# Two RWKV layers on one core: value rows spread over the partitions by transfers through DRAM in place of matmuls

## The chip, the core and the metric

The kernel runs on one core of one Trainium2 chip, as one launch. The metric is device microseconds for the whole program, the median over its runs. The engines are named as in the profile: PE (TensorE), DVE (VectorE), ACT (ScalarE), POOL (GpSimd) and SP (SyncE, which here only issues transfers). All five run their own instruction streams in order and meet at semaphores.

## What is computed

Two layers of the same kind follow each other over an input of 64 sequences, 64 tokens each, 256 channels, 32 heads of 8 channels. One layer, cut to what matters here:

```
xa  = layernorm(x);  sx = previous token's xa - xa
t   = tanh((xa + sx*maa_x) @ maa_w1)             # 5 x 32 ranks
xw, xk, xv, xr, xg = xa + sx*(maa_j + t_j @ maa_w2[j])   # j = w, k, v, r, g
w   = exp(-exp(time_decay + tanh(xw @ td_w1) @ td_w2))
r, k, v = xr @ Wr.T, xk @ Wk.T, xv @ Wv.T        # per head 8 channels
g   = silu(xg @ Wg.T)
per token, per head:  a   = k[i] * v[j]           # 8 x 8 outer product
                      out = sum_i r[i] * (u[i]*a[i,j] + s[i,j])
                      s   = a + w[i] * s          # the scan over the 64 tokens
x1  = x + (groupnorm(out) * gn_w + gn_b) * g @ Wo.T
xc  = layernorm(x1);  mix with the previous token -> xk2, xr2
x   = x1 + sigmoid(xr2 @ Wfr.T) * (relu(xk2 @ Wfk.T)**2 @ Wfv.T)
```

## The kernel before

**Tiling.** Eight sequences (512 tokens) make a tile, so a layer has 8 tiles, and the two layers have 16 items, n = 0 to 15. Channels lie on the partitions, in two halves h of 128. An item passes through a part a (norm, rank matmuls, the mixes, the projections k, v, r, g), a part b (the scan) and a part c (group norm, output projection, second norm, the feed-forward layer). The scan of an item has 16 steps, i = 8h + j: in step i the 128 partitions hold the 16 heads of half h times the 8 channels of k, and all of them need value channel j of their own head. DVE does the outer product in `b_outer` (L1105: a_in, four slots) and the scan in `b_scan` (L1120), ACT puts the initial state into a_in (`b_init`), POOL multiplies by r (`b_product`, L1004), and PE sums over the channels of k (`b_reduce`).

**How a value row reaches the partitions.** PE makes v in two matmuls for each half (`a_proj_v`). ACT copies it to v_sb and, rounded, to hi (`a_values`, L834 and L835); POOL subtracts the two into lo (`a_values_lo`, L989), so that hi + lo carry v exactly through matmuls of the rounded type. SP moves hi and lo into the tile v_stack by four transfers (`stack_v`, L337), which is waited for as a whole. Then `b_spread` multiplies a 0/1 matrix (kr, "spread", loaded as consts_r) with v_stack, and the row stands on all 128 partitions in the one PSUM bank bank_v. The bank is single, so `b_spread` i waits for `b_outer` i-1, and `b_outer` i for `b_spread` i. hi and lo also serve part a: the ranks t go through them into t_stack (`stack_t`, 24 transfers for each item), so that part a of the next item waits until stack_v has read them.

**What sets the order.** Parts of up to four items run interleaved. A round of the program holds the parts of four consecutive items; each engine but SP has a table of ticks (`plan_pe`, `plan_act`, `plan_pool`, `plan_dve`): within a round the steps run in the order of tick modulo 1440, and tick // 1440 says how many rounds behind the newest item a step belongs. `run_slots` writes out four rounds, loops over pairs of rounds, and writes out the last three. The ticks set an order alone; every step waits on semaphores for what it reads and for the buffer that it writes. SP's order is written out by hand, as a loop over s: load the next x, stack_t, the residual, the store of an item that is done, the row for part c, stack_v, the states. After the last item of layer 0 SP also loads the weights of layer 1 and waits there until each load has landed (L425, L438, L404, L412).

**Names to follow.** L445 is the helper that records nearly every matmul; L1072 is `a_mix` (the mixes, five times two halves), L983 POOL's share of them; L1170 to L1191 on DVE and the groups xk, c_two, c_one on PE and ACT are the feed-forward layer, which lives in one PSUM bank, bank_f. The tail of the item's part c, `c_gated_value` (L1186) and `c_output` (L1191), ends a round on DVE.

## Time and profile before

| | us |
|---|---|
| median of 3 runs (1060.55 to 1064.09) | 1062.71 |
| profiled execution, its own time | 1068.32 |
| profiled execution, span of its instructions | 1066.3 |
| PE / DVE / POOL / ACT busy | 909.2 / 863.8 / 697.2 / 525.2 |
| mean granted PE clock, share of full | 0.943 |

The profiled execution is 5.6 us above the median. The span falls into a beginning of about 170 us in which the rounds fill, a steady part from there to about 900 us, in which each item takes the same time but for the change of layers at 475 to 500 us, and an end of about 160 us in which the rounds empty. Busy shares over the whole span mix the three, so the views below are read by stretch. Matmuls are pipelined: a busy time of PE is not an occupied PE at its peak, and the durations of two DVE instructions in a row overlap by some 0.07 us.

### The profile page before, as it was taken

How to read it: one execution, taken by the hardware profiler on the slowest of the kernel's cores; microseconds unless marked ns; L12 is line 12 of the kernel's file. 1: busy time of each engine (PE TensorE's matmuls, PEld its weight loads, DVE VectorE, ACT ScalarE, POOL GpSimd, SP SyncE). 2: the span in 40 equal slices, each digit the busy share in tenths (PEclk: the TensorE clock that was granted, in tenths of full speed). 3: DMA queues.
4: the chain of work that ended last, by engine and by line, in shares of the span. 5: the costliest groups of instructions: out<-in, count | busy, mean ns of one | idle time of the engine just before them, and what ended most of it. 6: DMA issues, size and time to landing. Idle time of an engine off the chain costs nothing.

```text
span 1066.3 us, 15110 instructions
## 1 busy us (share of the span) xinstructions
PE 909.2 (85%) x3680; PEld 489.8 (46%) x3680; DVE 863.8 (81%) x1221; ACT 525.2 (49%) x1510; POOL 697.2 (65%) x681
## 2 busy tenths in 40 slices
PE   1688788989999999998999999999999999875555
PEld 1333334555545554545555555545454545433332
DVE  2268788989999999997999999999999999884212
ACT  4434255455555465655546565545565654423221
POOL 2357676676869686876868686969686877642101
PEclk9678898999999999999999999999999999996858
DMA  8130303222323122143222242323122131210000
...
DMA packets 64993, 68.42 MB, mean 64 GB/s; under 512 B 15416, under 2 KB 48696, under 8 KB 64704
## 3 DMA queue, kind: packets, MB, share of 16 engines
q1 hardware_dynamic: 64960, 68.06, 24.6%
q8 instruction: 11, 0.18, 0.1%
q14 instruction: 22, 0.18, 0.1%
...
## 4 chain that ended last, share of the span: by engine, by line
PE 44%; issue 16%; DVE 14%; ACT 8%; DMA 7%; POOL 7%; SPq 4%; DVEq 1%; ACTq 0%; POOLq 0%
PE bank L445 43%; DVE S L1120 3%; DVE a_in L1105 3%; DMA v_stack<-lo 3%; SPq L337 3%; POOL rS L1004 2%; DVE xk L1170 2%; ACT xhat L729 2%; DMA states<-state 2%; POOL rstd_c L953 1%; DMA rS<-weights 1%; DVE bank L1186 1%; DVE xf L1072 1%; POOL xf L983 1%; ACT xk L906 1%
## 5 line engine op out<-in xcount | busy, mean ns | idle before, releaser
L1004 POOL TENSOR_TENSOR rS<-S,r_sb 128x512 f32<-128x512 f32 x256 | 322.6, 1275 | 50.2 <-DVE S L1120 38.8
L1120 DVE TENSOR_TENSOR_SCAN S<-bank,a_in 128x512 f32<-128x512 f32 x256 | 308.3, 1210 | 0.4 <-ACT bank L819 0.4
L445 PE MATMUL bank<-xf,wa 128*128 128x512 f32 x576 | 281.6, 622 | 8.4 <-POOL xf L983 7.1
L983 POOL TENSOR_TENSOR xf<-xf,xa 128x512 f32<-128x512 f32 x160 | 187.4, 1181 | 74.6 <-DVE xf L1072 74.5
L1105 DVE TENSOR_TENSOR a_in<-bank,k_sb 128x504 f32<-128x504 f32 x256 | 171.5, 670 | 37.9 <-PE bank L445 29.4
L445 PE MATMUL bank<-v_stack,kr 128*128 128x512 f32 x256 | 150.1, 586 | 40.5 <-DVE a_in L1105 28.8
L445 PEld LDWEIGHTS bank<-xf,wa 128*128 128x128 f32 x576 | 109.1, 196 | 122.6 <-issue 104.6
L1072 DVE TENSOR_TENSOR xf<-bank,sx 128x512 f32<-128x512 f32 x160 | 107.5, 681 | 41.8 <-PE bank L445 41.3
L445 PE MATMUL bank<-t_stack,w 98*128 98x512 f32 x160 | 89.3, 581 | 14.2 <-DMA t_stack<-lo 9.2
L445 PEld LDWEIGHTS bank<-v_stack,kr 128*128 128x128 f32 x256 | 49.9, 195 | 84.6 <-DVE a_in L1105 56.3
L1008 POOL TENSOR_TENSOR c_one<-c_one 128x512 f32<-128x512 f32 x32 | 33.3, 1039 | 75.8 <-ACT c_one L900 75.8
L445 PE MATMUL bank<-wc,o_sb 128*128 128x256 f32 x256 | 71.0, 427 | 5.0 <-DVE o_sb L1158 3.3
L445 PE MATMUL bank<-xk,wc 128*128 128x512 f32 x128 | 66.6, 645 | 9.8 <-DVE xk L1170 8.2
L445 PE MATMUL bank<-rS,kc 128*32 128x512 f32 x512 | 69.4, 615 | 0.0
L445 PE MATMUL bank<-wc,c_one 128*128 128x256 f32 x256 | 61.9, 384 | 8.7 <-DVE x L1191 4.6
L900 ACT ACTIVATE c_one<-bank 128x512 f32<-128x512 f32 x32 | 19.1, 597 | 96.6 <-PE bank L445 96.6
L445 PE MATMUL bank<-wc,c_two 128*128 128x256 f32 x256 | 62.5, 388 | 3.2 <-ACT xk L906 1.7
L445 PEld LDWEIGHTS bank<-wc,o_sb 128*128 128x128 f32 x256 | 53.6, 215 | 23.3 <-DVE o_sb L1158 12.0
L840 ACT COPY r_sb<-bank 128x512 f32<-128x512 f32 x32 | 18.4, 576 | 85.8 <-PE bank L445 85.7
L906 ACT ACTIVATE xk<-bank 128x512 f32<-128x512 f32 x32 | 19.1, 597 | 84.2 <-PE bank L445 84.2
L445 PEld LDWEIGHTS bank<-t_stack,w 98*128 98x128 f32 x160 | 31.6, 198 | 62.1 <-issue 44.0
L950 POOL TENSOR_TENSOR veps_c<-sums_c,eps_c 128x4 f32<-128x4 f32 x16 | 3.2, 201 | 86.8 <-ACT unused L744 86.8
...
## 6 DMA issues: line engine op xcount, KB each, us to landing
t_stack<-hi SPq DMA_DIRECT2D x128, 64.0 KB, 2.0
v_stack<-hi SPq DMA_DIRECT2D x32, 256.0 KB, 3.7
v_stack<-lo SPq DMA_DIRECT2D x32, 256.0 KB, 4.9
x_in<-x SPq DMA_DIRECT2D x8, 512.0 KB, 4.7
x<-x SPq DMA_DIRECT2D x8, 512.0 KB, 3.7
...
layer_out<-x SPq DMA_DIRECT2D x8, 512.0 KB, 2.9
x_in<-layer_out SPq DMA_DIRECT2D x8, 512.0 KB, 4.4
```

The lines of the kernel that those rows point to most:

```text
L337: sp.dma_start(words(v_stack[64 * part:64 * part + 64, pp:4:2, :]), words(src[64 * pp:64 * pp + 64, :, :])).then_inc(v_stacked, 16)
L445: return pe.matmul(o, l, r, start=start, stop=stop, skip_group_check=True)
L729: act.activation(dst[:, q, :], src[:, q, :], ACT.Identity, bias=shift[:, q:q + 1], scale=rs[:, q:q + 1]).then_inc(done, 1)
L900: act.activation(kk[:, h, :], bank_f[:, :], ACT.Relu).then_inc(c_relu, 1)
L906: act.activation(rr[:, 2 * b:2 * b + 2, :], bank_f[:, :].rearrange("p (q c) -> p q c", c=C), ACT.Tanh, scale=0.5).then_inc(c_rr, 1)
L983: pool.tensor_tensor(o, o, xa[:, h, :, 1:], ALU.add).then_inc(a_xf, 1)
L1004: pool.tensor_tensor(rS[:, i % 8, :], S[:, i % 4, :], r_sb[:, c, i // HS, :], ALU.mult).then_inc(b_rS, 1)
L1008: pool.tensor_tensor(kk[:, h, :], kk[:, h, :], kk[:, h, :], ALU.mult).then_inc(c_kk, 1)
L1072: dve.tensor_tensor(xf[:, f % 2, h, :], in_bank_a[f"{MIX_NAMES[f]}{h}"][:, :], sx[:, h, :], ALU.mult)\
L1105: dve.tensor_tensor(cut(a_in[:, i % 4, :], 1), cut(bank_v[:, :], 0), cut(k_sb[:, c, h, :], 0), ALU.mult).then_inc(b_a, 1)
L1120: dve.tensor_tensor_scan(S[:, i % 4, :], bank_w[:, :], a_in[:, i % 4, :], 0.0, ALU.mult, ALU.add).then_inc(b_S, 1)
L1170: dve.scalar_tensor_tensor(xk2[:, h, :].rearrange("p (b t) -> p b t", t=SEQ), c_two[:, h, :].rearrange("p (b t) -> p b t", t=SEQ), C_("mix ...
```

## The change

- **The spread.** `b_spread`, the matrix kr with its load and its copy, v_stack and bank_v go. For each half, `keep_v` writes v_sb to a DRAM tensor (256 KB). For each step, `widen_v` reads the 16 rows that the step needs, each eight times, into one of four slots of v_wide (256 KB written). Each slot has a semaphore of its own.
- **The outer product.** The freed bank is now bank_k: ACT copies the half of k there (`b_keys`, two for each item), and `b_outer` reads k from it and v from the slot. It waits for the slot's transfer where it waited for `b_spread`.
- **The halves.** `a_values` no longer writes hi, `a_values_lo` is gone from POOL, and hi and lo have one half instead of two. The ranks of the next item wait for `stack_t` alone.
- **SP.** It gets a table too, `plan_sp`. The sixteen `widen_v` stand among the loads and stacks of other items, not in the order of i throughout, and the waits for the weights of layer 1 are steps of their own, apart from the loads that they wait for.
- **All tables** have new numbers, those of PE, ACT, POOL and DVE too, and the first round's extra steps (`opening_act`, `opening_dve`) have another order.

```diff
-T_DMAS, G_DMAS, V_DMAS = 6, 3 * BLK, 4
+T_DMAS, G_DMAS = 6, 3 * BLK
...
+    v_dram = nc.dram_tensor("v_kept", [2, HALVES, P, TOK], F32, kind="Internal").ap()
...
-        hi = sb("hi", [P, HALVES, TOK], F32R)
-        lo = sb("lo", [P, HALVES, TOK], F32R)
+        hi = sb("hi", [P, TOK], F32R)
+        lo = sb("lo", [P, TOK], F32R)
-        v_stack = sb("v_stack", [P, 4, TOK], F32R)
+        v_wide = sb("v_wide", [P, 4, TOK], F32R)
-        kr = sb("kr", [P, COLS_R["total"]], F32R)
...
+        def run_flat(eng, plan):
+
+            for s in range(ITEMS + 4):
+                for tick, step, *which in sorted(plan, key=lambda row: row[0] % TICKS):
+                    n = s - tick // TICKS
+                    if 0 <= n < ITEMS:
+                        step(n, n % 2, *which)
...
-            def stack_v(n):
-
-                sp.wait_ge(b_v, count(n - 1, STEPS, STEPS))
-                for part, src, made in ((0, hi, a_vhi), (1, lo, a_vlo)):
-                    sp.wait_ge(made, count(n, 2, 2))
-                    for pp in range(2):
-                        sp.dma_start(words(v_stack[64 * part:64 * part + 64, pp:4:2, :]),
-                                     words(src[64 * pp:64 * pp + 64, :, :])).then_inc(v_stacked, 16)
...
+            def keep_v(n, c, h):
+
+                sp.wait_ge(b_a, count(n - 2, STEPS, STEPS))
+                sp.wait_ge(a_v, count(n, 2, h + 1))
+                sp.dma_start(v_dram[c, h], v_sb[:, h, :]).then_inc(v_kept[h], 16)
+
+            def widen_v(n, c, i):
+
+                h, j = divmod(i, HS)
+                jq, jj = divmod(j, 4)
+                row = 32 * jj + HPH * jq
+                sp.wait_ge(v_kept[h], count(n, 16, 16))
+                if i >= 4:
+                    sp.wait_ge(b_a, count(n, STEPS, i - 3))
+                else:
+                    sp.wait_ge(b_a, count(n - 1, STEPS, STEPS - 3 + i))
+                src = v_dram[c, h, row:row + HPH, :].unsqueeze(1).to_broadcast([HPH, HS, TOK])
+                sp.dma_start(words(v_wide[:, i % 4, :]), src).then_inc(v_in[i % 4], 16)
...
+            plan_sp = (
+                (1081, next_x), (2361, switch_front), (2559, next_t, 0), (2628, next_t, 1), (2723, next_g),
...
+            run_flat(sp, plan_sp)
...
-                m = 2 * (jj % 2) + jq
-                mm(bank_v[:, :], R_("spread", m), v_stack[:, 2 * h + jj // 2, :]).then_inc(b_v, 1)
...
                 act.copy(v_sb[:, h, :], in_bank_a[f"v{h}"][:, :]).then_inc(a_v, 1)
-                act.copy(hi[:, h, :], in_bank_a[f"v{h}"][:, :]).then_inc(a_vhi, 1)
+
+            def b_keys(n, c, h):
+                act.wait_ge(a_k, count(n, 2, h + 1))
+                if h == 0:
+                    act.wait_ge(b_a, count(n - 1, STEPS, STEPS))
+                else:
+                    act.wait_ge(b_a, count(n, STEPS, HS))
+                act.copy(bank_k[:, :], k_sb[:, c, h, :]).then_inc(b_k, 1)
...
-            opening_act = ((428, decay2_hi), (536, rank2_hi), (977, rank2_l1_hi), (1205, constants_r),)
+            opening_act = ((491, decay2_hi), (972, rank2_hi), (1181, rank2_l1_hi),)
...
-                pool.tensor_tensor(lo[:, h, :], v_sb[:, h, :], hi[:, h, :].bitcast(F32), ALU.subtract).then_inc(a_vlo, 1)
...
-                dve.wait_ge(b_v, count(n, STEPS, i + 1))
+                if i % HS == 0:
+                    dve.wait_ge(b_k, count(n, 2, h + 1))
+                dve.wait_ge(v_in[i % 4], count(n, 64, 16 * (i // 4 + 1)))
...
-                dve.tensor_tensor(cut(a_in[:, i % 4, :], 1), cut(bank_v[:, :], 0), cut(k_sb[:, c, h, :], 0),
-                                  ALU.mult).then_inc(b_a, 1)
+                dve.tensor_tensor(cut(a_in[:, i % 4, :], 1), cut(bank_k[:, :], 0),
+                                  cut(v_wide[:, i % 4, :].bitcast(F32), 0), ALU.mult).then_inc(b_a, 1)
```

SP, from the store of the first finished item on, before: v_stack rows are `stack_v`, in brackets stand the semaphores waited for (b_a counts `b_outer`, a_thi and a_tlo are the ranks, c_out the end of part c).

```order
L342 DMA x<-x 128x4x256 [waits stored]
L350 DMA layer_out<-x 128x4x256 [waits c_out]
L346 DMA row_c<-state 128x16 [waits c_prev]
L337 DMA v_stack<-hi 64x2x512 [waits a_vhi,b_v]
L337 DMA v_stack<-hi 64x2x512
L337 DMA v_stack<-lo 64x2x512 [waits a_vlo]
L337 DMA v_stack<-lo 64x2x512
L297 DMA states<-state 128x144 [waits b_s0]
L293 DMA x_in<-x 128x4x256 [waits a_xhat,stored]
L302 DMA row_a<-state 128x8 [waits a_prev]
L302 DMA row_a<-state 128x8
```

SP, the same stretch of a round after: v_kept rows are `keep_v`, v_wide rows `widen_v`.

```order
L355 DMA v_wide<-v_kept 128x1x512 [waits b_a,v_kept1]
L355 DMA v_wide<-v_kept 128x1x512 [waits b_a,v_kept0] x7
L342 DMA v_kept<-v_sb 128x512 [waits a_v,b_a]
L365 DMA row_c<-state 128x16 [waits c_prev]
L355 DMA v_wide<-v_kept 128x1x512 [waits b_a,v_kept0]
L299 DMA x_in<-x 128x4x256 [waits a_xhat]
L308 DMA row_a<-state 128x8 [waits a_prev]
L308 DMA row_a<-state 128x8
L319 DMA t_stack<-hi 32x512 [waits a_thi,a_m]
L320 DMA t_stack<-hi 32x512
L319 DMA t_stack<-hi 32x512
L320 DMA t_stack<-hi 32x512
```

Where four transfers stood together behind one wait, nine now stand in three places, seven of them behind the first `keep_v`; the load of x and the stack of the ranks come after the seventh `widen_v` and its successor.

DVE, from the first `b_outer` of an item, before (a_in rows are `b_outer`, S rows `b_scan`, xx, ruk and x steps of other parts).

```order
L1105 TENSOR_TENSOR a_in<-bank,k_sb 128x8x63 [waits b_S,b_v,a_k]
L1079 SCALAR_TENSOR_TENSOR ruk<-bank,wa,k_sb 128x512 [waits a_r,a_ds,a_k]
L1105 TENSOR_TENSOR a_in<-bank,k_sb 128x8x63 [waits b_S,b_v]
L1120 SCALAR_TENSOR_TENSOR S<-bank,a_in 128x512 [waits b_s0,b_a,b_rS,b_w,wd_ready]
L1164 SCALAR_TENSOR_TENSOR x<-bank,x 128x512 [waits c_wo,res_loaded]
L1105 TENSOR_TENSOR a_in<-bank,k_sb 128x8x63 [waits b_S,b_v]
L1036 SCALAR_TENSOR_TENSOR xx<-sx,wa,xa 128x512 [waits a_sx,a_T]
L1036 SCALAR_TENSOR_TENSOR xx<-sx,wa,xa 128x512 [waits a_sx]
L1120 SCALAR_TENSOR_TENSOR S<-bank,a_in 128x512 [waits b_rS,b_s0,b_a]
L1105 TENSOR_TENSOR a_in<-bank,k_sb 128x8x63 [waits b_S,b_v]
L1079 SCALAR_TENSOR_TENSOR ruk<-bank,wa,k_sb 128x512 [waits a_r,a_ds,a_k]
```

DVE, from the first `b_outer` of an item, after; v_in0 to v_in3 are the four slots.

```order
L1146 TENSOR_TENSOR a_in<-bank,v_wide 128x8x63 [waits b_S,v_in0,b_k]
L1146 TENSOR_TENSOR a_in<-bank,v_wide 128x8x63 [waits b_S,v_in1]
L1205 SCALAR_TENSOR_TENSOR x<-bank,x 128x512 [waits c_wo,res_loaded]
L1076 SCALAR_TENSOR_TENSOR xx<-sx,wa,xa 128x512 [waits a_sx,a_T]
L1076 SCALAR_TENSOR_TENSOR xx<-sx,wa,xa 128x512 [waits a_sx]
L1146 TENSOR_TENSOR a_in<-bank,v_wide 128x8x63 [waits b_S,v_in2]
L1161 SCALAR_TENSOR_TENSOR S<-bank,a_in 128x512 [waits b_s0,b_a,b_rS,b_w,wd_ready]
L1120 SCALAR_TENSOR_TENSOR ruk<-bank,wa,k_sb 128x512 [waits a_r,a_ds,a_k]
L1146 TENSOR_TENSOR a_in<-bank,v_wide 128x8x63 [waits b_S,v_in3]
L1146 TENSOR_TENSOR a_in<-bank,v_wide 128x8x63 [waits b_S,v_in0]
L1161 SCALAR_TENSOR_TENSOR S<-bank,a_in 128x512 [waits b_rS,b_s0,b_a] x2
```

The first five `b_outer` of an item now stand closer together, the fifth (v_in0 again) right behind the fourth, and `b_scan` comes later.

PE, the feed-forward layer in a round before (xk, c_two are its matmuls, ruk and rS those of other parts).

```order
L445 MATMUL bank<-xk,wc 128x512 [waits c_xc,c_xk]
L445 MATMUL bank<-xk,wc 128x512
L445 MATMUL bank<-ruk,kc 128x512 [waits a_tlo,a_ruk]
L445 MATMUL bank<-xk,wc 128x512 [waits c_relu,c_xc,c_xk]
L445 MATMUL bank<-xk,wc 128x512
L445 MATMUL bank<-ruk,kc 128x512 [waits a_gate_done,a_ruk]
L445 MATMUL bank<-v_stack,kr 128x512 [waits b_a]
L445 MATMUL bank<-wc,c_two 128x256 [waits c_relu,c_xr]
L445 MATMUL bank<-wc,c_two 128x256 x3
L445 MATMUL bank<-v_stack,kr 128x512 [waits b_a]
L445 MATMUL bank<-rS,kc 32x512 [waits b_y,b_rS]
L445 MATMUL bank<-rS,kc 32x512 x3
```

PE, the same after.

```order
L505 MATMUL bank<-xk,wc 128x512 [waits c_xc,c_xk]
L505 MATMUL bank<-xk,wc 128x512
L505 MATMUL bank<-ruk,kc 128x512 [waits a_tlo,a_ruk]
L505 MATMUL bank<-xk,wc 128x512 [waits c_relu,c_xc,c_xk]
L505 MATMUL bank<-xk,wc 128x512
L505 MATMUL bank<-ruk,kc 128x512 [waits a_gate_done,a_ruk]
L505 MATMUL bank<-wc,c_two 128x256 [waits c_relu,c_xr]
L505 MATMUL bank<-wc,c_two 128x256 x3
L505 MATMUL bank<-t_stack,w 128x512 [waits t_wk_stacked,w2_ready,a_gate_done,wa_valid,a_tlo]
L505 MATMUL bank<-t_stack,w 128x512 [waits a_bonus,a_tlo]
L505 MATMUL bank<-t_stack,w 128x512 [waits a_bonus]
L505 MATMUL bank<-wc,c_two 128x256 [waits c_rr,c_xr]
```

The `b_spread` rows between the matmuls of the feed-forward layer are gone, and three rank matmuls (t_stack) stand before the second gate matmul.

## Rows read from the trace of the kernel before

**Rows 1.** Stretches of 50 us: length, busy us (instructions) of each engine, clock, DMA.

```profile
300.00:350.00 50.00, 46.98 (x195) 26.85 (x194) 47.00 (x68) 27.40 (x83) 38.69 (x36) 1.00 0.29 74
...
800.00:850.00 50.00, 47.03 (x196) 25.27 (x194) 47.33 (x69) 30.96 (x92) 37.22 (x37) 1.00 0.23 58
...
900.00:950.00 50.00, 42.16 (x152) 23.00 (x151) 42.30 (x58) 19.68 (x57) 32.40 (x30) 0.97 0.14 34
```

**Rows 2.** Chain that ended last, 536 to 606 us: start us, us, what.

```profile
536.27 10.93 PE bank L445 x39
...
568.88 0.65 SPq L337
...
570.97 4.95 DMA v_stack<-lo
...
576.05 0.51 PE bank L445
...
592.86 10.94 PE bank L445 x39
```

**Rows 3.** DVE groups, 250 to 850 us: busy us, mean ns, idle before, releaser.

```profile
L1120 DVE TENSOR_TENSOR_SCAN S<-bank,a_in 128x512 f32<-128x512 f32 x169 | 203.6, 1210 | 0.0
L1105 DVE TENSOR_TENSOR a_in<-bank,k_sb 128x504 f32<-128x504 f32 x168 | 112.5, 670 | 11.4 <-PE bank L445 10.9
L1072 DVE TENSOR_TENSOR xf<-bank,sx 128x512 f32<-128x512 f32 x108 | 72.6, 681 | 14.0 <-PE bank L445 13.7
```

**Rows 4.** The same view, whole span: PE, POOL, ACT on the value path.

```profile
L445 PE MATMUL bank<-v_stack,kr 128*128 128x512 f32 x256 | 150.1, 586 | 40.5 <-DVE a_in L1105 28.8 <-DMA v_stack<-lo 6.2 <-issue 5.5
...
L989 POOL TENSOR_TENSOR lo<-v_sb,hi 128x512 fp32r<-128x512 f32 x32 | 40.9, 1278 | 13.6 <-ACT hi L835 13.6
...
L835 ACT CAST hi<-bank 128x512 fp32r<-128x512 f32 x32 | 19.0, 592 | 0.0
```

**Rows 5.** DMA view: packets, MB, share; issues with count, KB, us to landing.

```profile
q1 hardware_dynamic: 64960, 68.06, 24.6%
...
v_stack<-lo SPq DMA_DIRECT2D x32, 256.0 KB, 4.9
...
x<-x SPq DMA_DIRECT2D x8, 512.0 KB, 3.7
...
layer_out<-x SPq DMA_DIRECT2D x8, 512.0 KB, 2.9
```

**Rows 6.** Tile v_stack: SP's issue in ns (min/median/max), us to landing.

```profile
L337 SPq DMA_DIRECT2D v_stack<-hi x32: 619/641/696, 55.8 to 909.1; - x32
...
DMA to landing us min/median/max: 3.3/4.4/6.5
```

**Rows 7.** Chain of work, 0 to 180 us: a_values of items 0 and 1.

```profile
54.58 0.58 ACT v_sb L834
...
105.82 0.59 ACT v_sb L834
```

**Rows 8.** DVE in time order, 40 to 125 us: first b_outer, items 0, 1.

```profile
63.88 0.68 DVE L1105 TENSOR_TENSOR a_in<-bank,k_sb 128x504 f32<-128x504 f32 x1 [7.78 <-issue]
...
114.69 0.68 DVE L1105 TENSOR_TENSOR a_in<-bank,k_sb 128x504 f32<-128x504 f32 x1 [4.11 <-PE bank L445]
```

**Rows 9.** Costliest groups on DVE, 60 to 250 us.

```profile
L1105 DVE TENSOR_TENSOR a_in<-bank,k_sb 128x504 f32<-128x504 f32 x55 | 36.9, 671 | 21.4 <-PE bank L445 13.5 <-issue 7.8
L1072 DVE TENSOR_TENSOR xf<-bank,sx 128x512 f32<-128x512 f32 x30 | 20.3, 681 | 7.1 <-PE bank L445 7.0
```

**Rows 10.** Busy time in stretches of 10 us, at the change of layers.

```profile
480.00:490.00 10.00, 7.08 (x29) 4.54 (x28) 5.68 (x8) 1.19 (x2) 4.97 (x5) 0.87 0.50 127
```

**Rows 11.** Busy time in stretches of 5 us, where the granted clock falls.

```profile
225.00:230.00 5.00, 3.65 (x16) 2.28 (x14) 3.99 (x5) 1.40 (x3) 5.00 (x5) 1.00 1.03 251
230.00:235.00 5.00, 3.81 (x9) 2.88 (x10) 3.15 (x4) 3.82 (x15) 2.17 (x3) 0.66 0.02 7
```

**Rows 12.** Costliest groups on DVE, 850 to 1066 us.

```profile
L1105 DVE TENSOR_TENSOR a_in<-bank,k_sb 128x504 f32<-128x504 f32 x33 | 22.1, 669 | 5.0 <-PE bank L445 5.0
```

More of the change, by code:

```diff
@@ L167, in build @@
         raw_w2 = [raw[0:RANK2_ROWS, layer * RANK2_COLS:(layer + 1) * RANK2_COLS] for layer in range(LAYERS)]
[L168 removed]
         raw_wd = S[:, :, :].rearrange("p s t -> p (s t)")
[L170 removed]
+        other = v_wide[:, :, :].rearrange("p f t -> p (f t)")
         w2_other, wd_other = other[0:RANK2_ROWS, :RANK2_COLS], other[:, RANK2_COLS:RANK2_COLS + 2 * C]
         bank = [ctx.enter_context(nc.psum_tensor(f"bank{i}", [P, TOK], F32)) for i in range(8)]
[L173 removed]
+        bank_a, bank_n, bank_f, bank_k, bank_w, bank_y = bank[0:3], bank[3], bank[4], bank[5], bank[6], bank[7]
         def cols(t, table, name, i=0, n=None):
@@ new lines, in next_t, with next_g, next_states, next_residual @@
+            def next_t(n, c, pair):
+                if n >= 1:
+                    stack_t(n, c, pair)
+            def next_g(n, c):
+                if n >= 1:
+                    stack_g(n, c)
+            def next_states(n, c):
+                if n >= 1:
+                    load_states(n, c)
+            def next_residual(n, c):
+                if n >= 1:
+                    load_residual(n, c)
+            def next_row_c(n, c):
+                if n >= 1:
+                    load_row_c(n, c)
@@ new lines, in _ @@
+            plan_sp = (
+                (1081, next_x), (2361, switch_front), (2559, next_t, 0), (2628, next_t, 1), (2723, next_g),
+                (2904, next_states), (3192, keep_v, 0), (3401, front_valid), (3649, keep_v, 1), (3978, switch_rest),
+                (4108, switch_proj), (4150, rest_valid), (4490, proj_valid), (4598, next_residual),
+                (5235, next_row_c), (5278, switch_norm), (5607, norm_valid), (6262, switch_ffn), (6794, ffn_valid),
+                (7130, store),
+                *at(widen_v, 3440, 3441, 3488, 3475, 3550, 3489, 3889, 3562, 4044, 4038, 4104, 4128, 4309, 4394, 4572, 4747),
+            )
@@ L1208, in _ @@
+                *at(b_scan, 2477, 2561, 2565, 2572, 2694, 2725, 2782, 2783, 2860, 2866, 3197, 3275, 3428, 3654, 3703, 3710),
             )
@@ L1290, in constants @@
     put("ident", 0, np.eye(P, dtype=np.float32))
-    for m in range(4):
-        row = ch % 64
-        put("spread", m, ((row[:, None] // HPH == m) & (row[:, None] % HPH == head[None])).astype(np.float32))
     for jq in range(2):
@@ L1308, in constants @@
             put("rstd", 4 * h + q, m)
-    return out, out_r, out_v
+    return out, out_v
 def kernel(**inputs):
```

318 lines of the change are left out of this document (149 added, 169 removed).

## The prediction

> **What bounds the kernel now.** I read the stretches of equal length first, since the whole span mixes a beginning, a steady part and an end. In the steady part DVE is busy 47.0 to 47.3 of 50 us and PE 47.0, at a granted clock of 1.00 [rows 1]. An item takes 56.6 us there: the feed-forward section on PE stands in the chain at 536.27 us and again at 592.86 us [rows 2]. So DVE works 0.943 x 56.6 = 53.4 us for each item and stands 3.2 us. PE's busy time counts pipelined matmuls, so its 47.0 is an upper bound of its load. DVE's instructions are neither fewer nor shorter afterwards: the floor of an item is 53.4 us, and over the steady part no more than some 3 us of each item can be won.
>
> The chain of waits says who holds DVE up. One turn of it is PE's feed-forward section (10.9 us and on), DVE, ACT, PE's projections, then from 568.88 to 576.05 us SP's four transfers of `stack_v`, the last landing after 4.95 us, and `b_spread` [rows 2]: 7.2 us of 56.6 in which the chain only moves value rows. The groups on DVE from 250 to 850 us, 10.6 items, give the price: `b_outer` stood 11.4 us, nearly all for PE (the spread), and the mixes of L1072 14.0 us, for PE too; `b_scan` stood for nothing [rows 3].
>
> **The change part by part.** The sum is made on the span of the profiled execution, 1066.3 us; the median is 3.6 us lower, and I subtract from the median.
>
> *Spread matmuls.* 16 for each item at 0.586 us, 150 us of PE in all [rows 4]; that is their pipelined duration, so PE loses at most 9.4 us for each item. PE's share of the time is worth nothing by itself: what counts is who waited. The 11.4 us of `b_outer` go whole, 1.08 us for each item [rows 3]. Of the 14.0 us of L1072, 4.3 are the change of layers (below); of the other 9.7 some go, because spread matmuls stand between the matmuls that the mixes wait for, and some stay, because the mixes wait for chains over ACT too. The ends are 0 and 9.7; no row lies nearer to either, and I take the middle, 4.9.
>
> *New waits of `b_outer`.* No row shows a DRAM to SBUF transfer of 256 KB of this form. Its bounds: 512 KB of x land 3.7 us after their issue, and v_stack's 256 KB after 3.3 to 6.5 us, 4.4 in the middle, when four are issued in a row [rows 5, 6]. I take 3.7, since a `widen_v` seldom has more than one before it. Writing 256 KB out I take at 2.5 us, a little under the 2.9 of 512 KB [rows 5]. The tightest place is the fifth `b_outer`: SP issues `widen_v` 5 (behind `b_outer` 1) ahead of `widen_v` 4. From the end of `b_outer` 1 that is 0.1 us to wake SP (an estimate), 0.64 to issue the first [rows 6] and 3.7 to land: 4.4 us. On DVE there lie six short instructions and one scan between; at 0.67 and 1.21 us [rows 3] that is 5.2 us. So it just fits; each microsecond of landing over 4.5 would cost DVE a microsecond for each item. I take 0.4 us for each item, from 0 to 1.5, 4.2 us from 250 to 850. The other places have more room. `widen_v` 8 and 9 stand behind the first stack of the next ranks, but have the feed-forward layer's DVE work before they are needed; `widen_v` 12 stands behind the store, which waits for the end of part c at the end of DVE's round, and then has several short DVE instructions and two scans of room. SP's own load: 16 issues of 0.64 us [rows 6] and two more, less four, so some 9 us more for each item, on a queue that is idle half the time.
>
> *The bank of k.* Two copies of about 0.59 us on ACT replace the two of hi at 0.592 [rows 4]: even on ACT. `b_outer` 0 and 8 wait for them, and each refill can start only when the last `b_outer` of the half before is done. The DVE work in between (three or more short instructions and two scans) hides 0.6 us; were it not there, two refills would cost 1.2 us for each item. Taken at 0.
>
> *The halves.* POOL loses two times 1.278 us for each item [rows 4], off the chain, since POOL is busy under 80% in the steady part [rows 1]. 0.
>
> *Transfers.* 18 of 256 KB for each item in place of 4: 59 MB more on 68, whose packets took 24.6% of the engines' time [rows 5]; by that rate 262 us more work for 260 GB/s gives a share near 46%. They delay the ranks' stack by up to 1 us each, which waits for nothing on DVE's side; taken at 0, and in the upper bound with the landing.
>
> The Trainium skill, page "DMA: Bandwidth & Descriptors", section "Rules for kernel authors", speaks against broadcasts: an outermost step of zero with c copies keeps a transfer on at most c engines. Here the 16 rows stand outermost and the eight copies inside, so by that rule all 16 engines work and the landing above stands; were the copies outermost, eight engines would need twice the transfer time. No run here shows it yet.
>
> *The change of layers.* From 480 to 490 us DVE is busy 5.7 of 10 us [rows 10], against 9.4 in the steady part: 3.7 lost while SP waited for weights with the next x and ranks queued behind. These waits now come after the next item's transfers. I take 3.5 off, from 0 to 4.5.
>
> *The beginning.* The value rows of item 0 were copied by 55.16 us and of item 1 by 106.41 [rows 7]; the first `b_outer` came at 63.88 and 114.69 [rows 8], 8.7 and 8.3 us later. Now it is 2.5 for writing out, 3.7 for `widen_v` and some 0.5 for two issues' wake: 6.7. That takes 2.0 and 1.6 us off where the chain stands on it. From 60 to 250 us `b_outer` stood 21.4 us in all, 7.8 of it and 4.1 for these two [rows 8, 9]; of the other 9.5 I take 7, since DVE isn't full there and another chain takes over sooner. Of L1072's 7.1 I take half again, 3.5. Less 0.4 us of new waits for four items, 1.6. Sum 2.0 + 1.6 + 7 + 3.5 - 1.6 = 12.5 (from 5 to 18).
>
> *The end.* `b_outer` stood 5.0 us [rows 12], before a part c that the change leaves alone. 0, from 0 to 5 off.
>
> Sum: steady 11.4 + 4.9 - 4.2 = 12.1, layers 3.5, beginning 12.5: 28 us. 1062.7 - 28 = **1034.7**. The favourable ends give 11.4 + 9.7 + 4.5 + 18 + 5 = 49, so 1014; the poor ends 11.4 + 0 - 15.9 + 0 + 5 = 0.5, so 1062.
>
> **The rivals.**
>
> *The clock takes it back (no change).* PE has 9.4 us less to do in an item. From 225 to 230 us PE was busy 3.65 of 5 us, then the clock stood at 0.66 (so partly on the lower of its two levels, 1.2 GHz), and DVE was busy 3.15 of 5, against 4.7 in the steady part: one such fall costs 1.5 us [rows 11]. With 47 - 8.3 = 38.7 of 50 us busy, PE is at 77%, about the 73% ahead of that fall. One or two falls for each of 14 items cost 21 to 42 us: 1056 to 1077, 1062 at 1.3 each. Against it: from 900 to 950 us PE was at 84% and the clock at 0.97 [rows 1], and the matmuls at half speed would raise PE's busy share again. The Trainium skill, page "TensorE: Matmul & The Clock Gate", Part 1, states the direction: the gate opens by recent activity, and an engine that idles is slowed. By that rule, this rival holds wherever PE's gaps gather; the trace agrees at 230 us.
>
> *SP holds the slots back (slower).* A wait on SP holds all that is behind it, and the landing may be nearer to the 6.5 us of v_stack's slowest [rows 6], since a queue at 46% also carries 512 KB and 1 MB loads. At the fifth `b_outer` a landing of L costs L - 4.5 for each item; at 6.5 that is 2.0 x 16 = 32 us, less the 0.4 already counted (6), 26: the gain is gone. That is the point from which it decides. At 8 us: 24 more, 1087. For it: the four slots and SP's order leave only that room. Against it: 512 KB from DRAM land in 3.7.
>
> *The new tables don't matter or the waits move on (better).* If DVE loses nearly all its standing time, up to 3.2 x 14 = 45 in the steady part and 20 around it: 1000.
>
> **How the numbers follow.** 0.3% of 1062.7 is 3.2 us, about what a measurement can tell from no change. Forecast (1014 to 1052): 0.62. Better than its favourable end: 0.05. The clock (1052 to 1077, most of it near 1062): 0.18, of which 0.06 faster by over 0.3%, 0.08 within and 0.04 slower. SP (1066 to 1100): 0.15, of which 0.02 within. Faster 0.73, within 0.10, slower 0.17. The range leaves 0.05 below and 0.16 above: 1012 to 1066.
>
> **What would show it.** Right: `b_outer` stands under 0.5 us for each item, on transfers of v_wide if at all; the time from one feed-forward section to the next is 54.5 to 55.5 us; DVE at 48.5 of 50; no wait on weights at 480 us; first `b_outer` near 60 us. Wrong: `b_outer` waiting for v_wide by microseconds at the fifth step (SP); a clock under 0.95 in the steady stretches with waits for PE (clock); or DVE busy as before, so that other waits took the place of the spread's.

## The result, and the profile after

The changed kernel takes 1047.8 us (median of 4 runs, 1046.38 to 1048.52), the kernel before 1061.6 beside it (1056.84 to 1064.09): ratio 0.987, 95% interval 0.984 to 0.991 (here and below, the kernel's median over that of the kernel before, run beside it). Forecast were 1034.7 and a range of 1012 to 1066: the sign holds, the gain is half of what was forecast. The spans of the profiled executions are 1046.7 and 1066.3 us, 19.6 us apart; before's lies 4.7 us above its median, after's 1.1 us below, so the medians differ by 13.8. The other 5.8 us belong to these two executions and not to the change.

The new path does what was said of it. After's transfers (queue with packets, MB, share; issues with count, KB, median us to landing; they answer to [rows 5]):

```profile
q1 hardware_dynamic: 97072, 126.53, 42.6%
...
v_wide<-v_kept SPq DMA_DIRECT2D x256, 256.0 KB, 3.6
...
v_kept<-v_sb SPq DMA_DIRECT2D x32, 256.0 KB, 2.7
```

And after's groups on DVE from 250 to 850 us (busy us, mean ns, idle before), where `b_outer` is L1146 and the mixes L1113, to lay beside [rows 3]:

```profile
L1146 DVE TENSOR_TENSOR a_in<-bank,v_wide 128x504 f32<-128x504 f32 x166 | 109.8, 672 | 0.3 <-DMA v_wide<-v_kept 0.3
L1113 DVE TENSOR_TENSOR xf<-bank,sx 128x512 f32<-128x512 f32 x104 | 68.5, 684 | 15.7 <-PE bank L505 15.1
...
L1227 DVE SCALAR_TENSOR_TENSOR bank<-xk,bank 128x512 f32<-128x512 f32 x20 | 13.9, 696 | 8.9 <-PE bank L505 8.9
```

`b_outer` stands for nothing (11.4 us before). But the mixes stand as long for PE as they did (15.1 us; 13.7 before), and DVE is later for PE elsewhere too. Where the time went is read from the ends of the items. Each row is the first `c_output` of an item on DVE (start us, us). Before, the outputs of items 0, 6 and 12:

```profile
204.27 0.68 DVE L1191 SCALAR_TENSOR_TENSOR x<-bank,x 128x512 f32<-128x512 f32 x1
...
551.30 0.68 DVE L1191 SCALAR_TENSOR_TENSOR x<-bank,x 128x512 f32<-128x512 f32 x1
...
890.88 0.68 DVE L1191 SCALAR_TENSOR_TENSOR x<-bank,x 128x512 f32<-128x512 f32 x1
```

After, the same items:

```profile
181.11 0.68 DVE L1232 SCALAR_TENSOR_TENSOR x<-bank,x 128x512 f32<-128x512 f32 x1
...
528.16 0.68 DVE L1232 SCALAR_TENSOR_TENSOR x<-bank,x 128x512 f32<-128x512 f32 x1
...
877.01 0.68 DVE L1232 SCALAR_TENSOR_TENSOR x<-bank,x 128x512 f32<-128x512 f32 x1
```

| stretch (to the end of) | before | after | difference | forecast |
|---|---|---|---|---|
| the beginning (item 0) | 204.3 | 181.1 | -23.2 | -12.5 |
| four items (4) | 229.4 | 232.2 | +2.8 | with the next but one |
| change of layers (6) | 117.6 | 114.9 | -2.7 | -3.5 |
| six items (12) | 339.6 | 348.8 | +9.2 | -12.1 with the four |
| the end (span) | 175.4 | 169.7 | -5.7 | 0 |

An item takes 339.6 / 6 = 56.6 us before and 348.8 / 6 = 58.1 after. The forecast had 54.5 to 55.5. So the steady part, where much of the gain was to come, lost 1.5 us for each item; the gain is that of the beginning and the end. Before's items in the steady part are of one length (56.4 to 56.7 us), so the 5.8 us probably lie in the beginning or the end; of the 23.2 and 5.7 us some 23 would then be the change's. Which of the two stretches holds them isn't known.

The stretches of 5 us show a beat that before doesn't have (length, busy us of PE, PEld, DVE, ACT, POOL, clock, DMA share, GB/s). After, in one item:

```profile
300.00:305.00 5.00, 4.61 (x33) 1.72 (x31) 4.17 (x6) 2.42 (x8) 4.13 (x7) 1.00 0.23 80
305.00:310.00 5.00, 3.49 (x7) 2.21 (x8) 4.91 (x11) 3.07 (x8) 4.19 (x4) 0.66 1.01 255
310.00:315.00 5.00, 4.62 (x13) 2.06 (x12) 3.95 (x8) 2.21 (x7) 1.85 (x3) 1.00 0.15 46
```

The granted clock falls once in each item but one. PE in order of time at that place (idle before, and its releaser, in brackets), and a stretch of 1 us in it:

```profile
304.10 0.51 PE L505 MATMUL bank<-t_stack,w 98*128 98x512 f32 x1
306.51 2.08 PE L505 MATMUL bank<-th_parts,wd 128*128 128x512 f32 x4 [1.90 <-DVE th_parts L1096]
308.38 4.31 PE L505 MATMUL bank<-xf,wa 128*128 128x512 f32 x8
...
307.00:308.00 1.00, 1.00 (x4) 0.71 (x4) 1.00 (x3) 0.26 (x2) 1.00 (x1) 0.50 0.93 313
```

PE stands 1.90 us for `th_parts`; the clock is 0.50 from 307 to 309 us, its lower level of 1.2 GHz, and 1.00 again from 310. This wait from 250 to 850 us, before and after (us in total, places, longest):

```profile
PE bank L445 <- DVE th_parts L1055: 1.6, 7, 0.2
...
PE bank L505 <- DVE th_parts L1096: 18.2, 10, 2.0
```

The one item without a fall is the one behind the change of layers. There the wait is shorter, and the clock stays up:

```profile
480.96 1.17 PE L505 MATMUL bank<-th_parts,wd 128*128 128x512 f32 x4 [1.00 <-DVE th_parts L1096]
...
481.00:486.00 5.00, 5.00 (x14) 2.41 (x14) 4.97 (x11) 3.87 (x12) 3.96 (x4) 1.00 0.95 269
```

That item takes 55.6 us, 2.5 less than those around it: 0.9 less of waiting, and the matmuls behind the wait take 1.6 less (1.17 and 3.66 us in place of 2.08 and 4.31). In the whole trace, eleven waits of 1.9 us at this place each have a fall behind them, and three of 1.0 us have none.

What holds `th_parts` up stands on ACT:

```profile
302.93 0.37 ACT L926 ACTIVATE v_eps<-bank,eps_t 128x128 f32<-128x128 f32 x1 [2.48 <-PE bank L505]
303.19 0.59 ACT L844 ACTIVATE bank<-bank 128x512 f32<-128x512 f32 x1
303.87 0.59 ACT L849 CAST th_parts<-bank 128x512 fp32r<-128x512 f32 x1
```

and on DVE:

```profile
303.42 1.12 DVE L1174 TENSOR_SCALAR root<-v_eps 128x128 int32<-128x128 int32 x1 [0.55 <-ACT v_eps L926]
304.46 0.67 DVE L1146 TENSOR_TENSOR a_in<-bank,v_wide 128x504 f32<-128x504 f32 x1
305.06 0.67 DVE L1113 TENSOR_TENSOR xf<-bank,sx 128x512 f32<-128x512 f32 x1
305.76 0.69 DVE L1096 TENSOR_TENSOR th_parts<-bank,th_parts 64x512 fp32r<-64x512 f32 x1
```

The new numbers put `v_eps`, which waits 2.48 us for the variance of another item, ahead of the decay's tanh (L844) and copy (L849); DVE's low part (L1096) stands behind the root's seed (L1174), a `b_outer` and a mix. How long the seed takes decides between the two waits. In the item behind the change of layers it finds POOL at rest:

```profile
478.67 0.23 DVE L1174 TENSOR_SCALAR root<-v_eps 128x128 int32<-128x128 int32 x1 [0.45 <-ACT v_eps L926]
```

So it is in all three items with a wait of 1.0 us. In the eleven with 1.9 us it starts beside POOL's product, takes 1.10 to 1.17 us and ends 0.08 us behind it: these 0.9 us are the difference of the waits. The tables show the order: on ACT `a_decay_tanh` was at 1768 and `c_var_eps` at 4876, 328 and 556 in the slot of 1440; now they are at 1838 and 4664, 398 and 344. On DVE the low part and the seed were at 13 and 141 and are now at 158 and 55.

### The profile page after: what moved, and what is told of

Its sections match the earlier page's. It is cut to its first block, busy times and chain, and to the rows that moved or that the text cites. A ratio compares the mean times of both kernels' runs of the same rounds, so it can differ in the third digit from the quotient of the medians.

```text
span 1046.7 us, 14949 instructions
## 1 busy us (share of the span) xinstructions
PE 855.5 (82%) x3424; PEld 436.9 (42%) x3424; DVE 858.5 (82%) x1221; ACT 522.3 (50%) x1509; POOL 657.1 (63%) x649
## 3 DMA queue, kind: packets, MB, share of 16 engines
q1 hardware_dynamic: 97072, 126.53, 42.6%
## 4 chain that ended last, share of the span: by engine, by line
PE 58%; issue 12%; ACT 10%; DVE 10%; POOL 5%; DMA 2%; SPq 1%; ACTq 1%; DVEq 0%; POOLq 0%
PE bank L505 55%; ACT c_one L774 2%; ACT unused L781 2%; DVE a_in L1146 2%; POOL c_two L1025 2%; PE bank L717 1%; POOL xf L1031 1%; ACT xc L947 1%; POOL rS L1045 1%; PE bank L516 1%; DMA rS<-weights 1%; DVE xk L1211 1%; DVE S L1161 1%; DVE xf L1113 1%; DVE gate L1132 1%
## 5 line engine op out<-in xcount | busy, mean ns | idle before, releaser
L505 PE MATMUL bank<-xf,wa 128*128 128x512 f32 x576 | 291.2, 635 | 15.6 <-ACT k_sb L873 6.0
L1146 DVE TENSOR_TENSOR a_in<-bank,v_wide 128x504 f32<-128x504 f32 x256 | 169.3, 672 | 2.2 <-DMA v_wide<-v_kept 2.2
L1113 DVE TENSOR_TENSOR xf<-bank,sx 128x512 f32<-128x512 f32 x160 | 105.2, 684 | 38.6 <-PE bank L505 37.8
L505 PE MATMUL bank<-t_stack,w 98*128 98x512 f32 x160 | 84.7, 579 | 13.8 <-DMA t_stack<-lo 10.7
L505 PE MATMUL bank<-xk,wc 128*128 128x512 f32 x128 | 68.2, 658 | 13.8 <-DVE xk L1211 12.2
L505 PE MATMUL bank<-wc,o_sb 128*128 128x256 f32 x256 | 65.3, 400 | 15.6 <-DVE x L1205 13.8
L1025 POOL TENSOR_TENSOR c_two<-xc 128x512 f32<-128x512 f32 x32 | 35.5, 1108 | 60.1 <-ACT xc L947 60.1
L505 PEld LDWEIGHTS bank<-wc,c_one 128*128 128x128 f32 x256 | 46.0, 189 | 39.9 <-issue 34.9
L505 PEld LDWEIGHTS bank<-wc,o_sb 128*128 128x128 f32 x256 | 47.9, 197 | 30.9 <-DVE x L1205 20.5
L1227 DVE SCALAR_TENSOR_TENSOR bank<-xk,bank 128x512 f32<-128x512 f32 x32 | 22.3, 696 | 46.8 <-PE bank L505 46.8
L505 PEld LDWEIGHTS bank<-wc,c_two 128*128 128x128 f32 x256 | 46.1, 189 | 29.2 <-issue 24.2
L879 ACT COPY v_sb<-bank 128x512 f32<-128x512 f32 x32 | 18.7, 585 | 68.2 <-PE bank L505 68.2
```

The costliest lines, as they stand in the source:

```text
L505: return pe.matmul(o, l, r, start=start, stop=stop, skip_group_check=True)
L1025: pool.tensor_tensor(c_two[:, h, :].rearrange("p (b t) -> p b t", t=SEQ), xc[:, h, :, :SEQ], xc[:, h, :, 1:], ALU.subtract).then_inc(c_sx, 1)
L1113: dve.tensor_tensor(xf[:, f % 2, h, :], in_bank_a[f"{MIX_NAMES[f]}{h}"][:, :], sx[:, h, :], ALU.mult)\
L1146: dve.tensor_tensor(cut(a_in[:, i % 4, :], 1), cut(bank_k[:, :], 0), cut(v_wide[:, i % 4, :].bitcast(F32), 0), ALU.mult).then_inc(b_a, 1)
L1227: dve.scalar_tensor_tensor(value, rr[:, 2 * b:2 * b + 2, :], 1.0, value, ALU.add, ALU.mult).then_inc(c_tmp, 1)
```

## The experiments

Theory: the value path is free, and the steady part is lost to this one chain, half of it as PE's wait and half through the clock. Rivals: the transfers (the DMA engines are busy 1.01 in the same 5 us), the path itself (landing, copies of k), SP's order, and the new numbers as a whole. A kernel's row from 250 to 850 us (busy us, clock) is the view that compares them; this is after's:

```profile
250.00:850.00 600.00, 535.85 (x2215) 277.19 (x2214) 551.29 (x788) 331.44 (x965) 424.29 (x414) 0.97 0.47 132
```

**PE kept at work.** In `a_decay2`, ahead of the wait for `th_parts`:

```diff
+                    pe.wait_ge(c_out, count(n - 3, 2, 2))
+                    for _ in range(3):
+                        mm(bank_f[:, :], ident, kc[:, 0:TOK])
                     pe.wait_ge(a_thp, count(n, 2, 2))
```

> The changed kernel with three more matmuls of 512 columns on PE (constants by constants, into the bank of the feed-forward layer while it is free, result unused) ahead of PE's wait for th_parts. In the changed kernel PE stands about 1.8 us there in each item and the granted clock is then 0.50 for some 3 us; three matmuls take 1.4 us. Theory, the clock: the half speed is what lengthens the item from 56.6 us to 58.1; with PE busy the clock stays at 1.00, the item takes about 56.6 us and the time falls by some 1.5 us for each of 12 items, to about 1030. Rival, the order: the wait for th_parts itself is what costs, and the half speed is hidden; the clock stays at 1.00 but the time remains at 1045 to 1050. Rival, the transfers (their engines are all busy in the same 6 us): neither changes, 1048.

1038.5 us, ratio 0.979 (0.976 to 0.981). PE in order of time, and the row from 250 to 850 us:

```profile
304.24 0.50 PE L505 MATMUL bank<-t_stack,w 98*128 98x512 f32 x1
304.57 2.74 PE L505 MATMUL bank<-kc 128*128 128x512 f32 x6
306.75 1.49 PE L505 MATMUL bank<-th_parts,wd 128*128 128x512 f32 x4
308.08 3.59 PE L505 MATMUL bank<-xf,wa 128*128 128x512 f32 x8
```

```profile
250.00:850.00 600.00, 553.17 (x2324) 285.90 (x2323) 561.66 (x802) 339.15 (x993) 429.61 (x421) 1.00 0.48 135
```

The matmuls of `th_parts` start no sooner than in the changed kernel (2.51 us behind the last `t_stack` matmul ahead of them, which starts at 304.24; there 2.41 behind 304.10), and still the item is shorter, 56.8 us: those that follow take 1.49 and 3.59 us in place of 2.08 and 4.31. More work on PE made the kernel 9.3 us faster. The fillers took 2.74 us, not the 1.4 that I expected. The clock is 1.3 us of each item; the transfers, which are the same, are out as the cause. The 9.3 us are less than the 18 expected: the beginning is 2.6 us longer, and the item behind the change of layers, which had no fall to lose, 1.3.

**The decay's chain moved forward**, whole, and its two parts alone:

```diff
-(1838, a_decay_tanh), (1868, a_decay_hi)     # ACT: whole, and ACT alone
+(1780, a_decay_tanh), (1782, a_decay_hi)
-(1598, a_decay_lo)                           # DVE
+(1490, a_decay_lo)                           # whole; DVE alone: 1500
```

> The changed kernel with the decay's chain moved forward: on ACT tanh and the copy of th_parts ahead of v_eps, on DVE the low part of th_parts ahead of the root's seed; nothing else. PE's wait for th_parts (1.8 us for each item) should fall under 0.3 us. Theory, the clock: without that gap the clock stays at 1.00, so the item loses both the wait and the half speed, at most 3.4 us for each item, down to DVE's 53.5 us of work: 54.5 to 55.5 us for an item, 1005 to 1020 in all. Rival, the order alone: the wait goes (1.8 us for each item), the half speed never cost anything: 56.3 us for an item, about 1025. Rival, the transfers or SP: the item stays at 58 us and another wait takes the place, 1048.

1023.5 us, ratio 0.965 (0.962 to 0.968); 55.7 us for an item, clock 1.00, and no wait of PE for the low part of `th_parts` is left among the larger ones. DVE there:

```profile
300.45 0.69 DVE L1096 TENSOR_TENSOR th_parts<-bank,th_parts 64x512 fp32r<-64x512 f32 x1 [0.60 <-ACT th_parts L849]
301.17 0.35 DVE L1174 TENSOR_SCALAR root<-v_eps 128x128 int32<-128x128 int32 x1
```

The 2.4 us that the item lost are 1.3 for the clock, as above, and 1.1 for the wait itself; the theory had asked for up to 3.4. The rest of the wait moved on: PE now stands for a mix, between the two pairs of `th_parts` matmuls, with the clock at 1.00:

```profile
PE bank L505 <- DVE xf L1113: 8.0, 10, 0.8
```

> The changed kernel with ACT's part alone moved: tanh and the copy of th_parts ahead of v_eps; DVE is as in the changed kernel, the low part behind root's seed, b_outer and a mix, and the seed waits for v_eps, which is now later. Theory: the low part comes no sooner, PE's wait stays at about 1.9 us or grows and the clock falls in each item as before: 58.1 us for an item or a little more, 1046 to 1052. Rival, ACT's place alone is what held th_parts up: PE's wait falls under 1 us and the time to 1023 to 1036.

1046.1 us, ratio 0.983 (0.977 to 0.989). From 250 to 850 us PE still waits:

```profile
PE bank L505 <- DVE th_parts L1096: 18.7, 10, 1.9
```

ACT's part alone changes nothing, since DVE's low part is still behind the seed.

> The changed kernel with one instruction moved: on DVE the low part of th_parts stands right behind the root's seed, ahead of one b_outer and one mix; ACT is as in the changed kernel. PE's wait there should fall from 1.9 us to about 0.7. Theory, the clock falls behind a long wait of PE and costs beside the wait: the clock stays at 1.00, the item loses 1.2 us of wait and 1.2 us of half speed, 55.7 us, about 1023 as with the whole chain moved. Rival, each microsecond of the wait costs alike and the clock still falls: 56.9 us for an item, 1036.

1036.8 us, ratio 0.974 (0.968 to 0.980): the rival's time, but not for its reason. Nine items of twelve have no fall and take 56.4 us; the three with one are the last two, at 58.1, and that of the change of layers, at 59.4. PE in order of time, in an item of 56.4 and in one of 58.1:

```profile
643.26 0.73 PE L505 MATMUL bank<-th_parts,wd 128*128 128x512 f32 x2 [0.71 <-DVE th_parts L1096]
644.57 0.73 PE L505 MATMUL bank<-th_parts,wd 128*128 128x512 f32 x2 [0.58 <-DVE xf L1113]
645.36 3.70 PE L505 MATMUL bank<-xf,wa 128*128 128x512 f32 x8
...
756.06 0.73 PE L505 MATMUL bank<-th_parts,wd 128*128 128x512 f32 x2 [0.71 <-DVE th_parts L1096]
757.37 0.73 PE L505 MATMUL bank<-th_parts,wd 128*128 128x512 f32 x2 [0.57 <-DVE xf L1113]
758.16 5.40 PE L505 MATMUL bank<-xf,wa 128*128 128x512 f32 x8
...
760.00:765.00 5.00, 4.63 (x10) 1.82 (x9) 3.68 (x8) 2.36 (x7) 2.55 (x3) 0.80 0.32 85
```

The same two waits stand ahead; behind one pair the clock stays at 1.00 and the eight matmuls take 3.70 us, behind the other it falls and they take 5.40. That is the price of one fall within one kernel: 1.7 us on PE, 58.1 - 56.4 = 1.7 in the item. Why it falls in some items and not in others stays open.

**The copies of k.** b_outer reads k from SBUF, in the new numbers and in the old:

```diff
-cut(bank_k[:, :], 0),
+cut(k_sb[:, c, h, :], 0),      # and no b_keys on ACT
```

> The changed kernel without the two copies of k to the bank: b_outer reads k from k_sb in SBUF, as before the change, and v_wide from SBUF too. Theory of the prediction: the copies cost nothing on ACT, so their absence saves nothing, and b_outer keeps its 0.67 us: 1048. Rival, the bank is there for DVE: with both operands in SBUF an instruction of 512 columns takes longer; the residual, which reads a bank, took 0.69 us and the feed-forward's mix, which reads SBUF alone, 0.75, so 0.05 us for each of 16 in an item, 0.8 us an item, 1048 + 11 = 1059 where DVE is the bound, and less where PE is. Second rival, ACT's 1.2 us for each item had been on the chain: faster, near 1040.

1106.2 us, ratio 1.043 (1.037 to 1.049): far over both. Its group on DVE, 250 to 850 us:

```profile
L1146 DVE TENSOR_TENSOR a_in<-k_sb,v_wide 128x504 f32<-128x504 f32 x156 | 140.7, 912 | 0.0
```

0.912 us in place of 0.672. Of the 116 instructions that stand alone in the view in time order, the 31 with POOL at rest took 0.67 us in the mean, the 58 with POOL busy all through 1.08, the longest 1.71; in the changed kernel none took over 0.68. The Trainium skill, page "SBUF — State Buffer", section "Who interferes with whom", says that a DVE instruction with two inputs in SBUF contends with a GpSimd instruction that reads SBUF; the trace agrees, and with one input in a bank it doesn't happen. So the bank is what the copies buy: 0.24 x 16 = 3.8 us of DVE for each item, and the items are 61.7 us in the mean, 3.7 longer than in the changed kernel.

The old numbers of PE, ACT, POOL and DVE with the new path, with and without the copies:

> The changed kernel's value path and SP plan, but PE, ACT, POOL and DVE run in the numbers of the kernel before, without the spread and the halves; the two copies of k stand behind the first copy of values and ahead of the eighth starting state. Theory, the new numbers give the gain back: the path costs nothing, PE does not stand before the second decay matmuls, the clock stays at 1.00, the item takes 54.5 to 56 us, 1025 to 1040. Rival, the path costs (widening, its waits, the copies of k): the item is at 58 us or more, 1048 and up. Third case: SP's order fits these numbers badly and b_outer waits for v_wide by microseconds, above 1060; then the run says nothing of the path.

1147.4 us, ratio 1.083 (1.080 to 1.087). ACT's largest wait from 250 to 850 us is that of the copies, for `b_outer`:

```profile
ACT bank L887 <- DVE a_in L1147: 113.0, 19, 7.8
```

> The kernel in the old numbers with the new value path, which took 1147 us, without the copies of k: b_outer reads k_sb. There ACT stood 10.7 us for each item in front of these copies, waiting for the last b_outer that reads the bank. Theory: it is that wait alone that made it slow; without it ACT doesn't stand, and the time is near the kernel before, 1030 to 1065, b_outer longer by 0.05 us at most. Rival: SP's order, made for the other numbers, holds v_wide back; then b_outer waits for v_wide by microseconds for each item and the time remains above 1100.

1144.8 us, ratio 1.079 (1.072 to 1.085). That wait is gone, and `b_outer` takes longer still:

```profile
L1147 DVE TENSOR_TENSOR a_in<-k_sb,v_wide 128x504 f32<-128x504 f32 x149 | 165.2, 1109 | 3.2 <-DMA v_wide<-v_kept 3.2
```

So these two don't tell the path from the numbers: the first pays for the place of the copies, the second 0.44 x 16 = 7 us for each item to POOL. What the new path costs in the old numbers stays open; that it waits 3 to 4 us in 600 for v_wide is all they show of SP.

**SP's order.** The waits for the new weights right behind their loads; then the loads and waits ahead of the next item's ranks:

```diff
-(3401, front_valid) (4150, rest_valid) (4490, proj_valid) (5607, norm_valid) (6794, ffn_valid)
+(2362, front_valid) (4109, rest_valid) (4110, proj_valid) (5279, norm_valid) (6263, ffn_valid)
```

> The changed kernel, but each wait of SP for the weights of the second layer stands right behind their load again, as in the kernel before; nothing else is moved. Theory of the prediction: the later place of these waits saves 3.5 us at the change of layers, so 1051 here, with a gap of DVE of some 3 to 4 us near 470 to 490 us. Rival: the gain there comes from elsewhere, 1048; or more than 3.5, since SP now also carries 16 widening transfers behind such a wait: 1053 to 1060.

1046.2 us, ratio 0.985 (0.982 to 0.987): no loss. The place of the waits behind the ranks is worth nothing.

```diff
-(4108, switch_proj), (4150, rest_valid), (4490, proj_valid)
+(3980, switch_proj), (3981, rest_valid), (3982, proj_valid)     # next_t of the next item: 3999
```

> The changed kernel, but at the change of layers SP loads the rest and the projections of the second layer's weights and waits for both ahead of the next item's ranks, as in the kernel before. Theory: it is this place, with the ranks queued behind the end of part a, that cost the kernel before 4.6 us there (an item of 61.2 us among those of 56.6); here the item at 470 us takes 61 to 63 in place of 59.3 and the time is 1050 to 1052. Rival: what the change won there does not hang on SP's order: 1046 to 1048, as with the waits right behind the loads.

1049.6 us, ratio 0.991 (0.988 to 0.994). The item at 470 us takes 63.8 us, 4.5 more, on a wait for the ranks that the changed kernel doesn't have there (PE, 400 to 560 us), and on a fall of the clock behind it (0.50 from 465 to 470 us):

```profile
PE bank L505 <- DMA t_stack<-lo: 3.6, 1, 3.6
```

Of the total only 1.8 us is seen, and the beginning of this run was 2.0 us shorter. Before, that item was 61.2 us among those of 56.6, and PE stood 2.9 us for the same ranks. So what the change won at the change of layers is that the ranks go ahead of the loads.

**The form of the broadcast.**

```diff
-v_dram[c, h, row:row + HPH, :].unsqueeze(1).to_broadcast([HPH, HS, TOK])
+v_dram[c, h, row:row + HPH, :].unsqueeze(0).to_broadcast([HS, HPH, TOK])
```

> The changed kernel with the widening written so that the eight copies are the outer dimension and the 16 rows the inner one; the rows then land in other partitions, so the output is not the reference's, and bytes and instructions are the same. The Trainium skill, page DMA: Bandwidth & Descriptors, section Rules for kernel authors, says that an outermost step of zero with c copies keeps a transfer on at most c engines, so 8 of 16 here. By that rule the landing of v_wide, 3.6 us in the middle, goes to 5 us and more, and b_outer begins to wait for v_wide: with 6 us some 1.5 us for each item at the fifth of 16, up to 1068. Rival, the engines are shared out otherwise: landing 3.6, 1048. Third case: the landing doubles and DVE has more room than the prediction gave it, 1048 to 1052.

1059.1 us, ratio 1.000 (0.997 to 1.003). Stretches of 1 us with widening transfers alone (clock, DMA share, GB/s), after and then this kernel:

```profile
320.00:321.00 1.00, 1.00 0.92 258
...
324.00:325.00 1.00, 1.00 1.01 307
```

```profile
329.00:330.00 1.00, 1.00 0.52 152
330.00:331.00 1.00, 1.00 0.55 147
```

The engines' mean busy share is about half, and about half the bytes move in a us. That is what the rule in the Trainium skill, page "DMA: Bandwidth & Descriptors", section "Rules for kernel authors", gives for eight copies outermost; which engines worked, these rows don't say. `b_outer` then waits for v_wide (DVE, 250 to 850 us):

```profile
DVE a_in L1146 <- DMA v_wide<-v_kept: 15.2, 16, 1.4
```

So the landing has little room: at half the rate the whole gain is gone. Most of it goes at the beginning: item 0 ends at 188.9 us, 7.8 later than in the changed kernel, and the twelve items after it lose 4.9 together.

**PE standing in line.** Sixteen waits in PE's order, no matmul:

```diff
+            def b_turn(n, c, i):
+                pe.wait_ge(b_a, count(n, STEPS, i) if i else count(n - 1, STEPS, STEPS))
+                *at(b_turn, 2301, 2333, 2453, 2503, 2505, 2592, 2599, 2693, 2769, ...),
```

> The changed kernel with sixteen waits more for each item in PE's order and no matmul: ahead of each b_outer's place PE waits until the b_outer before it is done, as the spread matmul with its one bank did; b_outer itself waits for PE no more than in the changed kernel. In the kernel before PE stood 14.4 us for b_outer from 50 to 250 us and 7.8 us in the 600 us after. Theory: PE standing in line behind b_outer, with the matmuls of the other stages queued behind it, is what made the beginning long; the first item's end, 181 us in the changed kernel and 204 before, comes 8 to 15 us later, and the time is 1058 to 1075. Rival: it is the value rows' way to b_outer (the first b_outer 5 us earlier) and the other order of the steps; the waits are mostly met and the time is 1048 to 1053.

1101.2 us, ratio 1.039 (1.033 to 1.044). Item 0 ends at 189.9, 8.8 us later, as the theory had it; but each later item takes 61.1, 3.0 more, which it hadn't. PE's largest wait from 250 to 850 us:

```profile
PE bank L505 <- DVE a_in L1150: 40.4, 31, 2.1
```

The places of these waits are mine, so the sizes are not those of the spread: from 50 to 250 us PE stood 16.8 us for `b_outer` here and 14.4 before, but from 250 to 850 us 40.4 here and 7.8 before. What they show: a wait for `b_outer` in PE's order is dear, also where it comes with no work.

**A version that beats both.** On top of the moved chain, four moves on DVE:

```diff
-(5685, c_gated_value, 0) (5741, c_gated_value, 1)   b_outer 11: 2969   b_scan 9: 2866
+(5692, c_gated_value, 0) (5742, c_gated_value, 1)   b_outer 11: 2925   b_scan 9: 2861
```

> The kernel with the whole decay chain moved forward (1023 us), and on DVE four more moves: b_outer 11 ahead of the low part of th_parts, where DVE stood 0.6 us for ACT, the two gated values of the feed-forward layer behind a b_outer and a scan, where DVE stood 0.9 us for PE. Theory, DVE's standing time counts: up to 1.5 us for each item, 1003 to 1015. Rival, PE's chain sets the item there (PE waits in turn for the residual, xc, xk and k_sb), and DVE's gaps cost nothing: 1020 to 1026, or a little more since the low part comes later.

1012.4 us, ratio 0.951 (0.945 to 0.957); 55.1 us for an item.

```profile
250.00:850.00 600.00, 548.71 (x2339) 280.69 (x2338) 570.95 (x822) 343.66 (x1003) 442.87 (x432) 1.00 0.48 137
...
L1227 DVE SCALAR_TENSOR_TENSOR bank<-xk,bank 128x512 f32<-128x512 f32 x22 | 15.0, 683 | 0.8
```

DVE is busy 571 of 600 us (551 in the changed kernel), and the gated values (L1227), which stood 8.9 us for PE, stand 0.8. DVE's gaps cost, against the rival, which had 1020 to 1026. The four moves were made together, and PE's wait for the mix fell too, from 8.0 to 2.1 us; which move paid isn't told apart. The items give 6.5 of the 11 us, the beginning 2.9 and the end 1.5.

## Why the prediction was right in sign and wrong in size

- *What is late next.* This step failed. The sum took off the spread's waits and half of the mixes', and named only `b_outer`'s own transfers as the next to be late. Of the mixes' 9.7 us 4.9 were to go; the wait rose to 15.1, since the matmuls that the mixes wait for stand behind PE's wait for `th_parts` at half speed (with the fillers it is 4.4). So the steady part, forecast at 12.1 us less, got about 12 longer, and DVE is busy 45.9 of 50 us, not 48.5: other waits took the place of the spread's, the last of the signs of being wrong that the prediction names. The place could be read: both kernels' tables are there. I priced the new order as if it moved only the value path. With the chain put right the item is at 55.7 us, just above the forecast 54.5 to 55.5, and the time at 1023.5.
- *The clock* was named as a rival, at 1.5 us for a fall and 1.3 falls for each item. Measured: one fall for each item but one, at 1.3 to 1.7 us. That falls would come and their price were right; the reason was not. It was a mean share of PE of 77%; measured are 89% (535.85 of 600 us), and 90% with the clock at 1.00 once the chain is moved (542.96). What stands ahead of each fall in the changed kernel's steady part is one long wait, and the prediction looked for none. That the time lies inside the stated range all the same is luck: the beginning gave more than forecast, the steady part lost, and the two errors partly cancel.
- *The spread's waits of `b_outer`* went whole, as taken: 11.4 to 0.3 us.
- *New waits of `b_outer`*: 4.2 forecast, 0.3 measured. Landing 3.7 taken, 3.6 measured; writing out 2.5 and 2.7. The rival on SP did not come true in this form; with the copies outermost 11 us are lost, most of them at the beginning.
- *The bank of k* at 0 holds for the place that the new numbers give it. In the old numbers' place ACT stood 113.0 us for it in 600, some 11.9 for each item of 63.4 us (the 10.7 in the expectation went by items of 56.6). What I had missed is what the bank is for.
- *Transfers*: share 46% forecast, 42.6% measured; no wait for them stands among the larger ones. The prediction's "262 us more work" is what before's packets took; 59 MB more at 260 GB/s are 227 us, and with these its 46% comes out.
- *Change of layers*: 3.5 forecast; 2.7 by the table, 4.5 when put back; against its neighbours that item was 4.6 us longer and is now 1.2. Right in size, wrong in part of the reason: not the waits' later place but the ranks ahead of the loads.
- *The beginning*: 12.5 forecast, 23.2 measured, outside 5 to 18 (at least 17.4, if all of the 5.8 us lie there). The first `b_outer` came at 58.9, 5.0 us earlier, where 2.0 were taken. The way from the copy to it is 6.6 us, as forecast; missed was that `keep_v` and `widen_v` need the first half alone, copied by 52.23 (ACT, L879), where `stack_v` waited for both (55.16). The waits put back on PE cost 8.8 us. The other 9 us stay open; the order of the steps, which was not tried alone, may be in them.
- *The end*: 0 forecast, 5.7 measured; the bound of 5 was `b_outer`'s standing time, which is 0.0 there now. That this is the reason isn't shown: the 5.8 us of the executions are as large.
